# New call orders in the ramp and the last steps of a pipelined 24-unit transformer kernel, and a finer wait of the down projection

## The edit

`FULL_STEPS` ends at 20 instead of 22, so steps 20 and 21 are written out too. The calls of the ramp (steps 0 to 6) and of the last four steps (20 to 23) stand in new orders on all four compute engines; the calls themselves are the same, and from `unify(22)` on TensorE's order is as before. In `ff_down_of`, the wait for all three gated blocks becomes one wait for each block ahead of its matrix product. (On ScalarE `gelu_table(23)` stands for `gelu_table(22)`; the function doesn't use its argument.) The diff is cut: of each engine the first part of the ramp is shown, and of TensorE parts of the last steps too.

```diff
@@ -265,7 +265,7 @@
-        FULL_STEPS = range(STAGES, 22)
+        FULL_STEPS = range(STAGES, 20)
...
-                pe.wait_ge(ff_gated, nth(u, FF_BLOCKS, FF_BLOCKS - 1))
-
                 pe.wait_ge(ff_xn_ready, u + 1)
                 for k in range(FF_BLOCKS):
+                    pe.wait_ge(ff_gated, nth(u, FF_BLOCKS, k))
                     rows = P if k < FF_BLOCKS - 1 else FF_LAST
                     last = mm(out_of(u)[:, :], w2_sb[0:rows, layer % 2, k, :], ff_hidden[0:rows, k, :], start=k == 0,
                               stop=k == FF_BLOCKS - 1)
@@ -903,105 +902,105 @@
                 project(0, 0, 1)
...
@@ -903,105 +902,105 @@
                 project(0, 0, 1)
                 a_turn_out(1, 1)
                 project(0, 1, 1)
-                a_turn_normed(1, (a_on_ready, 4))
                 project(0, 1, 0)
-                project(0, 0, 0)
-                a_unify(1)
-                project(1, 0, 1)
-                project(1, 1, 1)
                 project_v(0, 0)
                 project_v(0, 1)
+                project(0, 0, 0)
+                a_turn_normed(1, (a_on_ready, 4))
+                project(1, 1, 1)
+                a_unify(1)
+                project(1, 1, 0)
+                project(1, 0, 1)
                 project(1, 0, 0)
-                project(1, 1, 0)
                 turn_unit(0, 1, 1)
                 turn_unit(0, 1, 0)
                 turn_unit(0, 0, 0)
                 scores(0, 0)
                 turn_unit(0, 0, 1)
+                scores(0, 1)
                 turn_normed_seq(1)
-                scores(0, 1)
                 project(2, 1, 1)
-                project(2, 1, 0)
                 project(2, 0, 0)
                 project(2, 0, 1)
+                project(2, 1, 0)
                 turn_unit(1, 1, 1)
                 project_v(1, 0)
+                turn_unit(1, 1, 0)
                 project_v(1, 1)
-                turn_unit(1, 1, 0)
+                turn_unit(1, 0, 0)
+                turn_unit(1, 0, 1)
                 project(3, 1, 1)
-                turn_unit(1, 0, 0)
-                project(3, 1, 0)
-                turn_unit(1, 0, 1)
                 scores(1, 0)
                 scores(1, 1)
+                project(3, 1, 0)
                 mix_near(0)
+                project_v(2, 0)
                 mix(0)
                 project_v(2, 1)
+                turn_unit(2, 1, 1)
                 unify(0)
+                project(3, 0, 1)
+                ff_turn(0)
+                turn_unit(2, 1, 0)
                 project(3, 0, 0)
-                project_v(2, 0)
-                ff_turn(0)
-                turn_unit(2, 1, 1)
-                project(3, 0, 1)
-                turn_unit(2, 1, 0)
+                turn_unit(2, 0, 0)
                 ff_turn_back(0)
...
             def last_steps():
 
+                project(20, 1, 1)
+                project(20, 1, 0)
+                turn_unit(19, 1, 1)
+                unify(17)
+                project_v(19, 0)
+                turn_unit(19, 1, 0)
+                project(20, 0, 1)
+                ff_turn(17)
+                project(20, 0, 0)
+                turn_unit(19, 0, 0)
+                project_v(19, 1)
+                turn_unit(19, 0, 1)
+                ff_turn_back(17)
+                scores(19, 0)
+                scores(19, 1)
+                ff_up(17, 0)
+                ff_up(17, 1)
+                mix_near(18)
+                mix(18)
+                ff_down_of(17)
+                unify(18)
...
                 project(22, 1, 1)
                 project(22, 1, 0)
+                turn_unit(21, 1, 1)
                 unify(19)
+                project(22, 0, 0)
                 project(22, 0, 1)
-                project(22, 0, 0)
                 ff_turn(19)
-                turn_unit(21, 1, 1)
+                turn_unit(21, 1, 0)
                 project_v(21, 0)
-                turn_unit(21, 1, 0)
                 project_v(21, 1)
+                turn_unit(21, 0, 0)
                 ff_turn_back(19)
-                turn_unit(21, 0, 0)
+                turn_unit(21, 0, 1)
                 ff_up(19, 0)
-                turn_unit(21, 0, 1)
                 scores(21, 0)
                 ff_up(19, 1)
                 mix_near(20)
-                mix(20)
                 ff_down_of(19)
                 scores(21, 1)
-                unify(20)
-                project(23, 0, 1)
-                turn_unit(22, 1, 1)
-                ff_turn(20)
+                mix(20)
                 project(23, 1, 0)
                 project(23, 1, 1)
-                project_v(22, 0)
+                unify(20)
+                turn_unit(22, 1, 1)
                 project_v(22, 1)
+                ff_turn(20)
+                project(23, 0, 1)
+                project(23, 0, 0)
                 turn_unit(22, 1, 0)
                 ff_turn_back(20)
...
+                turn_output(20)
                 mix_near(21)
-                turn_output(20)
                 mix(21)
-                project_v(23, 1)
                 turn_unit(23, 1, 1)
                 unify(21)
                 turn_unit(23, 1, 0)
                 project_v(23, 0)
                 ff_turn(21)
                 turn_unit(23, 0, 0)
+                project_v(23, 1)
+                turn_unit(23, 0, 1)
                 ff_turn_back(21)
-                turn_unit(23, 0, 1)
-                ff_up(21, 0)
                 scores(23, 0)
                 scores(23, 1)
+                ff_up(21, 0)
                 ff_up(21, 1)
+                mix_near(22)
                 ff_down_of(21)
-                mix_near(22)
                 turn_output(21)
                 mix(22)
                 unify(22)
@@ -1380,100 +1419,100 @@
             def first_steps():
 
                 shift(0)
+                a_take_out(7)
                 shift(1)
-                a_take_out(7)
                 square(0, 0, 1)
                 square(0, 1, 1)
                 square(0, 1, 0)
                 square(0, 0, 0)
+                take_v(0, 0)
                 a_take_normed(1)
+                square(1, 1, 1)
                 logarithms(0)
                 first_guess(0)
+                square(1, 1, 0)
+                square(1, 0, 1)
+                square(1, 0, 0)
+                take_v(0, 1)
                 square_seq(1, 0)
-                square(1, 0, 1)
-                take_v(0, 0)
-                square(1, 1, 1)
-                square_seq(1, 1)
-                square(1, 0, 0)
-                square(1, 1, 0)
                 take_unit(0, 1, 1)
-                take_v(0, 1)
                 take_unit(0, 1, 0)
                 take_unit(0, 0, 0)
+                square_seq(1, 1)
+                logarithms(1)
+                take_unit(0, 0, 1)
                 take_normed_seq(1)
-                take_unit(0, 0, 1)
-                logarithms(1)
+                first_guess(1)
                 shift(2)
                 shift(3)
-                first_guess(1)
                 square(2, 1, 1)
+                exponentials(0)
                 square(2, 1, 0)
-                exponentials(0)
                 square(2, 0, 1)
                 square(2, 0, 0)
                 take_unit(1, 1, 1)
...
                 rotate(0, 0, 1)
                 rotate(0, 1, 1)
+                rotate(0, 1, 0)
                 bound_squares(0)
                 add_logarithms(0)
+                rotate(0, 0, 0)
                 newton(0)
-                seq_power(1, 0)
                 scale_unit(0, 1, 1)
-                rotate(0, 1, 0)
-                rotate(0, 0, 0)
                 scale_unit(0, 1, 0)
                 scale_unit(0, 0, 0)
-                seq_power(1, 1)
+                seq_power(1, 0)
+                rotate(1, 0, 1)
                 scale_unit(0, 0, 1)
                 bound_squares(1)
-                rotate(1, 0, 0)
+                seq_power(1, 1)
                 rotate(1, 1, 1)
...
@@ -2273,124 +2378,124 @@
                 cosines(0, 0, 1)
                 sines(0, 1, 1)
                 cosines(0, 1, 1)
+                cosines(0, 1, 0)
+                sines(0, 1, 0)
                 sum_squares(0, 1)
                 sum_squares(0, 0)
                 cosines(0, 0, 0)
+                sines(0, 0, 0)
+                cosines(1, 1, 1)
                 a_add_bias(1)
                 centre_seq(1, 0)
-                sines(0, 0, 0)
+                sines(1, 0, 1)
+                sum_squares(1, 0)
+                cosines(1, 1, 0)
+                cosines(1, 0, 1)
                 variance_seq(1, 0)
-                sines(0, 1, 0)
-                cosines(0, 1, 0)
+                sines(1, 1, 1)
+                sum_squares(1, 1)
                 add_normed_seq(1)
                 centre_seq(1, 1)
-                cosines(1, 1, 1)
-                sum_squares(1, 0)
-                sines(1, 1, 1)
+                cosines(1, 0, 0)
                 variance_seq(1, 1)
                 sines(1, 0, 0)
```

(262 more changed lines are left out.)

264 lines of the change are left out of this document (123 added, 141 removed).

## What the kernel has to compute

```python
def reference(x, ...):                       # x: 16 x 256 x 128, float32
    x = x + layernorm(attention(layernorm(x)))     # 16 heads of 8, full softmax
    return x + layernorm(local_transformer(layernorm(x)))

def local_transformer(x):                    # DEPTH 6
    for i in range(6):
        x = attn_layer(shift_tokens(x), ...) + x
        x = ffn_layer(shift_tokens(x), ...) + x
    return x

def attn_layer(x, Wqkv, qs, ksc, Wo):        # 16 heads of 64
    q, k, v = jnp.split(x @ Wqkv, 3, -1)
    q, k = l2norm(q) * qs, l2norm(k) * ksc
    q = q * cos * scale + rotate_half(q) * sin * scale
    k = k * cos / scale + rotate_half(k) * sin / scale
    return local_attention(q, k, v) @ Wo     # windows of 32, each sees itself and the one before

def ffn_layer(x, g, bln, W1, b1, W2, b2):
    xn = layernorm(x) * g + bln
    a, gate = jnp.split(xn @ W1 + b1, 2, -1)
    return a * gelu(gate) @ W2 + b2          # inner width 341
```

## Baseline

| | |
|---|---|
| median of three runs | 501.39 us |
| the profiled execution's own time | 503.42 us |
| its span, slowest core (all cores) | 501.6 us (494.9 to 501.6) |
| busy: PE, DVE, POOL, ACT | 447.2, 399.4, 348.4, 338.4 us |

### Its profile

How to read it: one execution, slowest core, us unless ns; L and a number is a source line. 1 busy time by engine, 2 the same in 40 slices (tenths; PEclk the granted TensorE clock), 3 DMA queues, 4 the chain that set the end, 5 groups by cost and what they waited for, 6 DMA issues and landing times.

```text
span 501.6 us, 18388 instructions; the slowest of 8 cores (494.9 to 501.6 us)
## 1 busy us (share of the span) xinstructions
PE 447.2 (89%) x7172; PEld 313.1 (62%) x7172; DVE 399.4 (80%) x726; ACT 338.4 (67%) x643; POOL 348.4 (69%) x501
## 2 busy tenths in 40 slices
PE   6889984988989999999999999899998999978683
PEld 4555533456657676677667676667667666766572
DVE  3689778788888898889888898789888898784513
ACT  2166653657868787877888878787887788757231
POOL 4100348888788988898889898788989778875201
PEclk8899996889999999999999999999999999997768
DMA  5920030011103232323323232223322141010200
GB/s 124 240 67 1 2 137 1 7 34 44 39 14 87 43 83 75 95 51 86 80 65 107 54 87 74 56 64 106 85 62 75 39 129 25 18 44 5 66 22 11
DMA packets 25029, 31.43 MB, mean 63 GB/s; under 512 B 4720, under 2 KB 15728, under 8 KB 24944
## 3 DMA queue, kind: packets, MB, share of 16 engines
q1 hardware_dynamic: 24176, 29.53, 22.3%
q10 hardware_dynamic: 768, 0.72, 0.6%
HBM read 18.18 MB, written 0.26 MB: 37 GB/s over the span
## 4 chain that ended last, share of the span: by engine, by line
PE 31%; POOL 18%; issue 15%; DVE 8%; SPq 6%; DMA 5%; ACT 2%; POOLq 0%; DVEq 0%; ACTq 0%
PE quad L667 6%; POOL area L1683 6%; PE quad L756 5%; POOL area L1692 5%; DMA band<-probs_t 4%; PE rest L813 4%; PE rest L705 4%; PE rest L681 4%; SPq L368 3%; POOL area L1698 3%; PE rest L734 2%; PE quad L850 2%; DVE probs_t L2174 2%; SPq L372 2%; PE rest L865 1%
## 5 line engine op out<-in xcount | busy, mean ns | idle before, releaser
L1683 POOL TENSOR_TENSOR area<-area 128x512 f32<-128x512 f32 x96 | 120.5, 1274 | 9.4 <-DVE area L2121 7.0
L1692 POOL TENSOR_TENSOR area<-area,rnorm 128x512 f32<-128x512 f32 x96 | 99.2, 1045 | 3.7 <-POOL rnorm L1656 0.4
L667 PE MATMUL quad<-w_qkv_sb,shifted 128*128 128x512 f32 x192 | 97.3, 611 | 0.8 <-DVE area L2121 0.5
L705 PEld LDWEIGHTS rest<-ident_f,area 128*128 128x128 f32 x384 | 43.9, 144 | 46.4 <-issue 31.6
L2136 DVE TENSOR_TENSOR area<-quad,table 128x512 f32<-128x512 f32 x96 | 64.9, 680 | 5.2 <-ACT area L1235 5.0
L705 PE MATMUL rest<-ident_f,area 128*128 128x128 f32 x384 | 61.8, 285 | 7.9 <-ACT k_t L1272 5.3
L2121 DVE TENSOR_TENSOR area<-quad,table 128x512 f32<-128x512 f32 x96 | 65.0, 680 | 0.1
L1235 ACT ACTIVATE area<-quad 128x512 f32<-128x512 f32 x96 | 55.9, 595 | 11.0 <-PE quad L667 10.5
L756 PE MATMUL quad<-band,v_sb 64*64 64x64 f32 (+1 forms) x1536 | 50.9, 252 | 12.6 <-DMA band<-probs_t 8.6
L2104 DVE TENSOR_REDUCE sumsq<-area 128x16 f32<-128x1024 f32 x48 | 58.1, 1213 | 1.7 <-ACT area L1235 0.4
L1698 POOL TENSOR_TENSOR area<-area,row_inv 128x1024 f32<-128x1024 f32 x24 | 45.7, 1903 | 13.7 <-DVE row_inv L2166 13.6
(11 more groups left out here) (142 smaller groups left out, 819.2 us busy)
## 6 DMA issues: line engine op xcount, KB each, us to landing
band<-probs_t SPq DMA_DIRECT2D x170, 64.0 KB, 2.0
w_qkv_sb<-in_w_qkv SPq DMA_DIRECT2D x18, 512.0 KB, 4.6
w_o_sb<-in_w_o SPq DMA_DIRECT2D x6, 512.0 KB, 5.1
w_sb<-in_w SPq DMA_DIRECT2D x6, 341.0 KB, 5.6
w_sb<-in_w SPq DMA_DIRECT2D x6, 192.0 KB, 5.2
scales_sb<-in_scales SPq DMA_DIRECT2D x6, 128.0 KB, 4.4
band<-probs_t ACTq DMA_DIRECT2D x10, 64.0 KB, 2.3
area<-in_qk_pad SPq DMA_DIRECT2D x2, 256.0 KB, 5.3
```

Of the source, the lines that this page charges most:

```text
L667: mm(unit_ps[side][half], shifted[:, seq, tile * P:(tile + 1) * P], w_qkv_sb[:, layer % 2, at:at + CHUNK], start=True, stop=True).then_inc ...
L705: last = mm(turn_ps[:, i * P:(i + 1) * P], rotated[:, u % 2, side, at:at + P], ident_f[:, :], start=True, stop=True, is_transpose=True)
L1683: tt(rotated[:, u % 2, side, at], rotated[:, u % 2, side, at], by_sin[:, side, at], ALU.add)\
L1692: tt(unit, unit, rnorm[:, side, heads].unsqueeze(2).broadcast_to([P, CHUNK_HEADS, HEAD_DIM]), ALU.mult)\
```

## On the chip

Run time went down by 0.77%.

The changed kernel takes 499.62 us (median of 21 runs, from 497.94). The kernel before, run beside it as often, takes 504.89 us; its three runs known ahead of the prediction had a median of 501.39. The ratio is 0.9923, with a 95% interval of 0.9896 to 0.9950: faster by 0.8%, clear of the noise, 3.9 us of the 501.4 (2.5 to 5.2 us). In a later series it was 0.9907 (0.9873 to 0.9942). Medians are of all runs, but a ratio compares only the runs in which no die shows a lower clock, so it isn't the quotient of the two medians (that would be 0.9896 here).

A forecast was written before the change was run, and what follows sets the result against it. The prediction took TensorE to bound the kernel in mid-run, busy 15.31 of 16 us. Ramp 2.5, steady steps 1 and last units 1 sum to 4.5 us off 501.4: 496.9 us, 8 times in 10 between 489.5 and 502.5.

The forecast's parts named there:

- The sum: Whole kernel: 2.5 us (ramp) + 1 us (steady steps) + 1 us (last units) = 4.5 us off 501.4, so 496.9 us.
- The ramp, counted as 2.5 us: Steps 0 to 6: about a third of 8.5 us of TensorE's waits for k copies and band taken back, 2.5 us net.
- The finer wait in mid-run, counted as 1 us: Steady steps: first product starts once one of three blocks is gated; 1 us, part of it moving into the next wait.
- The finer wait at the end, counted as 1 us: Last units, with one 2.6 us wait: one block in three products overlaps the gate, gaining 1 us.
- Steps 20 to 23, counted as nothing: Last steps: reordering steps 20 to 23 counted as nothing, gain and loss together.
- the way to the slower side: Band late twice more in ramp, once at end: 6 us longer less 2 us, 505.5 us; over 2% slower has chance 0.03.

## Review

### Why the direction was right, and why the size and two steps were not

**The outcome.** The main cause of the gain of 0.8 to 0.9% is two changes of about equal size: with the new ramp alone the kernel took 0.9947 of the time of before, with the finer wait of the down projection alone 0.9950, with the new orders of steps 20 to 23 alone 1.0006. The new ramp takes 2 us of waiting out of TensorE between the mixing of unit 0 and that of unit 5, and the finer wait shortens the end, where one small call waits for the other, by 0.5 to 1.7 us behind the mixing of unit 20. The product, 0.9903, is within the intervals of both series of the changed kernel (0.9907, 0.9873 to 0.9942, and 0.9923, 0.9896 to 0.9950).

**The size.** The sum took 4.5 us off 501.39 us. Measured were 3.9 us by the ratio, so the sum was near; but the base was the median of three runs, and 21 runs put it at 504.89 us. Against that base the forecast of 496.9 us asks for 8.0 us, twice what was measured. The step that failed is to take the base as exact where its three runs spread from 500.75 to 510.11. Nor is 504.89 the value for good: in two later series the same kernel had 500.6 us (35 runs) and 503.36 us (17 runs), and the changed kernel went from 499.62 to 496.16 us, so between series the times move by nearly as much as the forecast gain. That the sum came near is in part luck by the traces: the mid-run term was too high, and a loss in the last steps was not in it. The measured 499.62 us lies in the range of 489.5 to 502.5 us.

**The ramp, counted as 2.5 us.** The new ramp alone measured 2.7 us (0.8 to 4.6) in time, and 1.8 us in the lead at the mixing of unit 5 (182.8 us as the median of five profiles with the new ramp, 184.65 us as that of four with the old). The reason given was a third off TensorE's waits for the band of the probabilities and for ScalarE's copies of k, and it was half right. The waits for the band, 3.2 us or more on most cores before, fall to under 1 us on most, and those of the turns for the copies of k fall from 4.9 to 2.5 us, but GpSimd's scaling, waited for 1.1 us before, now holds TensorE up once for 2.9 us. From the mixing of unit 0 to that of unit 5 TensorE idles 6.4 us with the old order (median of 32 cores) and 4.35 us with the new (40 cores), and is busy 77.3 and 77.5 us: the gain of this stretch is less waiting. The hole from 70 to 85 us, where TensorE is busy 8.84 of 15 us before and 8.83 after, wasn't touched: the prediction held that a new order on TensorE alone can't fill it, and the new orders on all four engines didn't either. The lead isn't banked step by step: between the second profiles of before and of the changed kernel it is 2.4 us at the mixing of unit 2 (133.3 against 130.9 us), 0.1 us at that of unit 3 (150.8 against 150.7), 2.6 us at that of unit 4 (169.2 against 166.6) and 1.6 us at that of unit 5, since the mixings stand at other places of the new order.

**The finer wait in mid-run, counted as 1 us.** The finer wait alone measured 2.5 us (0.8 to 4.2) in time, for this term and the next together, which were 2 us. By the traces this one missed. Between the mixing of unit 5 and that of unit 17 kernels with the coarse wait took 192.2 to 193.1 us, those with the finer wait 191.5 to 193.1: 0.3 us between the medians, 192.7 and 192.4, in a spread of over 0.9 us. The wait of the down projection for the gated blocks went, all 1.3 us of it in 166 us, and the next projection waited 2.3 us for its shifted input in its place (1.0 and 1.7 us in two other kernels with the finer wait). That input comes from an earlier down projection by way of VectorE's add and ScalarE's shift, each in the queue of its own engine; that this chain takes the gain back is a reading of the traces, which no run tested.

**The finer wait at the end, counted as 1 us.** With the old order of the last steps it gains about what was forecast: from the mixing of unit 20 to the end 69.1 and 69.5 us in two kernels with the finer wait, 70.0 to 70.8 in three with the coarse one and the same order, 0.5 to 1.7 us. The long wait for the gated blocks only falls from 2.8 to 2.4 us. At the last unit nothing else is left to do, and the way from the start of VectorE's gate (the products with the gelu, ahead of the down projection) to its add behind the down projection falls from 1.89 to 1.44 us.

**Steps 20 to 23, counted as nothing.** This missed too, by the traces. With the new orders of these steps the stretch from the mixing of unit 17 to that of unit 20 takes 48.6 to 49.0 us in three traces, and 46.3 to 46.5 us in five with the common order. A gain behind it gives part back: the stretch from unit 17 to the end is 118.4 us with these orders alone against 116.8 and 117.5 us before, though the times don't show this loss (ratio 1.0006, 0.9973 to 1.0040). The first cause that the trace shows is an output projection put straight behind a down projection: it waits 0.54 us for the add that frees their common bank, the turn behind it 0.34 us for its input, and one step later a turn 0.7 us for ScalarE's copy of the turn ahead of it. The three make up the 1.6 us of more idle time (2.35 against 0.75 us); the other 0.6 us of the stretch are the same number of products taking longer, and no wait explains them. What the prediction had as the way to the slower side, a queue that stands behind a late input, is what happened here, at the end and smaller. (Its sum for that side, 501.4 + 6 - 2, is 505.4 and not 505.5 us.) The Trainium skill ("PSUM — Partial Sum Buffer", Engine vs sequencer instructions) says that matrix products start and complete in program order; the trace agrees: the projection behind the waiting product starts only after it, and then without a wait of its own.

**What stays open.** By how much the kernel with new ramp, finer wait and old orders of steps 20 to 23 is faster than the changed one: 494.5 against 496.16 us on one chip, faster in 63 of 72 pairs of runs, but in their traces only 0.4 to 1 us of the lead arises where the two programs differ. And what the clock adds to the gain of the ramp: with the old ramp TensorE ran at 1.2 GHz for mostly 3.4 to 6.8 us between 95 us and the mixing of unit 5, with the new one for none in 38 of 40 cores. No run changed the clock and left the order alone, but the cores of the old order differ in it: from the mixing of unit 0 to that of unit 5 TensorE was busy 77.1 us in the 19 cores with 3.4 us at 1.2 GHz and 78.9 us in the 10 with 6.8 us, and idled 6.2 and 6.4 us. So more half clock makes the busy time longer and hardly touches the waits, and the waits are where the two orders differ.

### What to carry to other kernels

In a chain of engines that is full in mid-run, a shorter wait on one engine can be taken over by the next wait, as here; count it where nothing stands behind it, at the end. When a call order is changed, look at which bank or buffer each neighbour shares: two users of one bank put side by side expose the read between them, here 0.54 us. Before a gain of one per cent is forecast, the base must be known to better than that, and a lead read from one trace needs a second trace of the kernel before: here one profile overstated it by 2.8 us (187.5 against 184.7 us).

### What the runs showed of the hardware that was not expected

TensorE's clock differed in the ramp, though both orders do the same work. With the old order it went to 1.2 GHz for 6.8 to 13.7 us from about 75 to 80 us on, where TensorE is busy 8.8 of 15 us, and then again for 3.4 us or more, beginning between 99 and 107 us, in 30 of 32 cores (four profiles). With the new order it went there once between 60 and 145 us, for 13.7 to 17.1 us from 72 to 80 us on, and never in those 8 us in 40 cores (five profiles). From 60 us to the mixing of unit 5 the half-clock time of the two is about equal (16.3 and 15.7 us in the mean of the cores), but the second fall of the old order lies around the mixing of unit 0, where TensorE has work to do.
